# Unread matmuls in a fused attention and feed-forward kernel: other counts, other places

### Which function is being tuned?

```python
# attention, 16 heads of 8 channels
qkv = x @ qkv_w + qkv_b
attn = softmax(einsum('bnhd,bmhd->bhnm', q, k) * scale)
out = einsum('bhnm,bmhd->bnhd', attn, v).reshape(b, n, c) @ proj_w + proj_b
# feed-forward, hidden size 512; tlin(x, w, s) = einsum('bsi,oi->bso', x, w) * s
h = silu(tlin(x, w1)) * tlin(x, w2)
h = gelu(tlin(h, h1)); h = gelu(tlin(h, h2))
ffn = tlin(h, w3)
# the layer
x = x + layernorm(attention(layernorm(x)))
x = x + layernorm(ffn(layernorm(x)))
```

### What was edited?

The unread matmuls behind the first v go from 11 to 23. In body 0, six behind every fourth step become four at another step of each four, and two more where no weights are left to turn; the turning and splitting of the weights moves by two steps. A new function, `stay_busy`, waits for the bank of a coming fill and issues unread matmuls into it: six ahead of the gate and up products (u = 34) and six ahead of the first h2 product (u = 3), in every body that has those products.

```diff
-        BUSY_FIRST = {8: 8, 24: 2, 34: 11}
+        BUSY_FIRST = {8: 8, 24: 2, 34: 23}
...
+            def stay_busy(b, name, n):
+
+                bank = begin(b, name)
+                for _ in range(n):
+                    nc.tensor.matmul(bank, qkvp[:, 0, :P], qkvp[:, 0, :], start=True, stop=True)
...
-                if b == 0 and u % WEIGHT_STEP == 0 and u // WEIGHT_STEP < TURNED:
+                if b == 0 and u % 4 == 1:
+                    pe.wait_ge(w_lo, min(u // WEIGHT_STEP, TURNED) + 1)
+                    keep_busy(4)
+                if b == 0 and u % WEIGHT_STEP == 2:
                     n = u // WEIGHT_STEP
-                    turn_weights(n, list(turned_weights())[n][0])
-                if b == 0 and u % 4 == 3:
-                    if u // WEIGHT_STEP < TURNED:
-                        pe.wait_ge(w_lo, u // WEIGHT_STEP + 2)
-                    keep_busy(6)
+                    if n < TURNED:
+                        turn_weights(n, list(turned_weights())[n][0])
+                    else:
+                        keep_busy(2)
...
+                if u == 34 and valid(b - 1):
+                    stay_busy(b, "up0", 6)
                 if 35 <= u < 43 and valid(b - 1):
...
+                if u == 3 and valid(b - 2):
+                    stay_busy(b, "h2_0", 6)
                 if isinstance(b, int):
                     early(b, u)
...
-                if isinstance(b, int) and b == 0 and u % WEIGHT_STEP == 1 and u // WEIGHT_STEP < TURNED:
+                if isinstance(b, int) and b == 0 and u % WEIGHT_STEP == 3 and u // WEIGHT_STEP < TURNED:
```

### What does the profiler show before the change?

How to read it: one execution, slowest core, us unless ns; L and a number is a source line. 1 busy time by engine, 2 the same in 40 slices (tenths; PEclk the granted TensorE clock), 3 DMA queues, 4 the chain that set the end, 5 groups by cost and what they waited for, 6 DMA issues and landing times. The chain is left out here.

```text
span 1546.6 us, 25110 instructions
## 1 busy us (share of the span) xinstructions
PE 1399.4 (90%) x7292; PEld 696.2 (45%) x7292; DVE 1137.0 (74%) x1967; ACT 984.3 (64%) x1654; POOL 489.0 (32%) x617
## 2 busy tenths in 40 slices
PE   6998999999999999999999999999989999998774
PEld 3443444444444444444444444444444444443443
DVE  3565878787887878787887878797887878685432
ACT  0353566767676775767676776777676776766332
POOL 2100223334233333334233333334332333222223
PEclk8698999999999998999999999999999999998978
DMA  5012120203121121203121121203121121200000
GB/s 129 12 37 33 30 39 23 38 15 60 19 50 28 38 35 28 38 14 59 18 48 28 37 36 29 37 14 59 18 52 24 38 35 31 34 21 15 12 0 14
DMA packets 54324, 51.15 MB, mean 33 GB/s; under 512 B 10232, under 2 KB 36216, under 8 KB 54264
## 3 DMA queue, kind: packets, MB, share of 16 engines
q1 hardware_dynamic: 54272, 50.50, 17.2%
HBM read 11.61 MB, written 4.19 MB: 10 GB/s over the span
## 5 line engine op out<-in xcount | busy, mean ns | idle before, releaser
L818 DVE TENSOR_REDUCE maxes<-s_ps 128x2 f32<-128x1024 f32 x506 | 615.3, 1216 | 262.0 <-PE s_ps L527 261.8
L657 ACT ACTIVATE probs<-sT_ps 128x512 f32<-128x512 f32 x1024 | 555.4, 597 | 345.7 <-PE sT_ps L508 343.7
L508 PE MATMUL sT_ps<-q_rows,k_rows 26*128 26x512 f32 x1024 | 280.1, 511 | 25.3 <-ACT probs L657 25.2
L540 PE MATMUL o_ps<-probs,v_cols 128*16 128x512 f32 x2048 | 287.3, 635 | 3.9 <-DVE o_group L696 3.7
L527 PE MATMUL s_ps<-k_rows,q_rows 24*128 24x512 f32 x1012 | 262.6, 515 | 18.3 <-DVE maxes L818 10.0
L508 PEld LDWEIGHTS sT_ps<-q_rows,k_rows 26*128 26x128 f32 x1024 | 105.0, 187 | 357.8 <-issue 215.0
L412 PE MATMUL fill_ps<-hid_a,h1T 128*128 128x512 f32 x768 | 227.9, 424 | 22.7 <-DVE hid_a L702 14.2
L412 PE MATMUL fill_ps<-hid_a,h2T 128*128 128x512 f32 x768 | 236.2, 426 | 6.2 <-ACT pre L567 4.7
L412 PEld LDWEIGHTS fill_ps<-hid_a,h1T 128*128 128x128 f32 x768 | 133.9, 192 | 86.4 <-issue 32.9
L412 PEld LDWEIGHTS fill_ps<-hid_a,h2T 128*128 128x128 f32 x768 | 135.3, 194 | 54.9 <-issue 22.5
L567 ACT ACTIVATE pre<-fill_ps,sh 128x512 f32<-128x512 f32 x128 | 88.0, 688 | 98.4 <-PE fill_ps L412 97.0
(11 more groups left out here) (100 smaller groups left out, 1588.3 us busy)
## 6 DMA issues: line engine op xcount, KB each, us to landing
q_rows<-q_split SPq DMA_DIRECT2D x256, 48.0 KB
k_rows<-k_split SPq DMA_DIRECT2D x256, 48.0 KB
o_chan<-o_group SPq DMA_DIRECT2D x256, 32.0 KB
x_in<-in_L_attn_x SPq DMA_DIRECT2D x16, 256.0 KB, 2.9
x_res<-in_L_attn_x SPq DMA_DIRECT2D x16, 256.0 KB, 3.3
out_x<-y_out SPq DMA_DIRECT2D x16, 256.0 KB, 3.3
q_rows<-max_rows SPq DMA_DIRECT2D x128, 8.0 KB
gated<-in_L_ffn_h_w SPq DMA_DIRECT2D x1, 1024.0 KB, 8.4
```

The source lines that it names most:

```text
L508: nc.tensor.matmul(sT_ps[:, sT_bank(u), :], k_rows[strip, g, P * kt:P * kt + P], q_rows[strip, g, :], start=True, stop=True).then_inc(sT_d ...
L540: last = nc.tensor.matmul(o_ps[32 * i:32 * i + 2 * D, :], v_cols[:, kt, 4 * g + i, :], probs[:, t % 2, i, :], start=(kt == 0), stop=(kt == 3))
L657: nc.scalar.activation(probs[:, t % 2, i, :], sT_ps[:, sT_bank(u), :], ACT.Exp, scale=SCALE).then_inc(exp_done, 1)
L818: nc.vector.reduce_max(maxes[:, g % 2, qt, i:i + 2], banks, AX.X).then_inc(max_done, 1)
```

### How fast was the old version?

| | before |
|---|---|
| time, median of 3 | 1549.9 us |
| the profiled execution: time, span | 1548.38 us, 1546.6 us |
| TensorE busy | 1399.4 us, 90% |
| VectorE busy | 1137.0 us, 74% |
| ScalarE busy | 984.3 us, 64% |
| GpSimd busy | 489.0 us, 32% |
| mean granted TensorE clock | 0.939 |
| row maximum on VectorE, mean of one | 1216 ns |

### What did the forecast say?

TensorE was taken to set the steady bodies' end, VectorE close behind, so its clock decides. Start -9, gate -16, h2 +4 and first body -3 sum to -24 us: 1526 us, range 1503 to 1544.

### What happened to the run time?

Run time went down by 2.9%.

The changed kernel takes 1502.28 us (median of 4 runs, 1499.78 to 1504.87), against 1548.55 us (median of 4 runs, 1542.6 to 1550.69) for the kernel before: a ratio of 0.9707, interval 0.9673 to 0.9741.

The account below looks back on a forecast made before the run.

Parts of the forecast that it names:

- The first body: Body 0: 74 unread matmuls for 96 and less half clock around 105 to 157 us, -3 us.
- The start: Behind the first v: twelve more matmuls fill the 3.05 us wait for the keys and avoid half clock, -9 us.
- The steady bodies: Six matmuls at the gate's 1.56 us wait remove most low-clock stretches, -16 us; six before h2, +4 us.
- The six ahead of the h2 product: Before the first h2 product: they meet a 1.38 us exponentials wait, less in other bodies, so cost +4 us.
- The strongest way to a slower kernel: Clock falls as before, six before h2 delay attention outputs about 0.8 us in 16 bodies: some 1562 us; slower 0.08.

### Why was the prediction wrong?

The prediction was -24 us, the kernel is 46 us faster. The direction held. One term, the first body's, was missized by far; the start's came out near in the trace of the whole change, but filling the gap alone gains nothing that can be told; and that of the steady bodies came out near by luck.

**Main cause.** The largest part of the gain, about half, is the first body's new arrangement: fewer unread matmuls in it, and the unread matmuls and the turning and splitting of the weights at other steps. With it alone the kernel took 1525.13 us for 1546.86 (22 of the 46 us, ratio 0.985); with its places but the old count of 96 matmuls it still took 1528.52 us, 17 us faster, so the places matter more than the 22 matmuls left out. The clock did not give it: with this part alone the executions had on average 170 us at half clock, 22 of the kernel before 176, and between two traces with some 40 us at half clock each, the way from first to third v is 147.4 us with it and 165.6 us without it. In one tile of body 0 at full clock, turning to turning of weights takes 3.89 us for 5.51: 0.46 us by two matmuls fewer, the other 1.16 us by order. The turned weight's way over ScalarE and VectorE now runs under the attention outputs, where before TensorE waited 0.55 us for it, and the plain scores no longer wait 0.47 us for VectorE's row maxima. That tile gained much; over seven of them at full clock order gives 4.9 us and the smaller count 2.0 us (38.90, 34.01 and 32.04 us). The second cause is the half clock: about 69 us for 189 us of the profiled executions. In the steady bodies and at the end the six matmuls ahead of the gate and the six ahead of the first h2 product, together and without the rest, remove most of it and are worth 13 us (1533.36 us for 1546.0). The two early parts together give 26 us (1520.21 us), and 26 + 13 leave some 7 of the 46 us, no more than the intervals allow.

**The first body, said to give -3 us. This is the step that failed.** The term named 74 unread matmuls for 96 and some less half clock, and put the move to other steps at nothing, without a reason. Even the count was priced low: at the 0.246 us that the prediction itself took for one, 22 matmuls are 5.4 us. The kernel with this part alone was 22 us faster (13 to 33), and in the trace of the whole change the way from the start of body 0 to the third v is 14.4 + 8.0 = 22.4 us shorter, some of it by the half clock at the start. What the step missed is that the unread matmuls were themselves behind a wait: for eight of the eleven turned weights TensorE waited 0.3 to 1.1 us until the weight was split, and in the tiles without weights the lump of six left TensorE waiting 0.5 us for the exponentials in the tile's other half (tile 4.88 us before, 3.96 us after with the same count). Those waits stood in the trace of before: from first to third v 4.6 us for split weights and 3.5 us for the exponentials, which with this part alone are 2.0 and 0.5 us.

**The start, said to give -9 us by filling a 3.05 us gap.** The gap went, the score pairs stayed 1.31 us apart instead of 2.30, and body 0 began 8.4 us earlier: right in the trace of the whole change. Not in the sum is that the twelve added matmuls overfill the gap: the first scores start 6.75 us behind v for 5.54. And filling the gap alone gained nothing that can be told (1544.66 for 1546.86 us, interval on both sides of 1): in its trace the clock fell again in the first body, and the steady bodies were 6 us longer. Nor does the gap by itself make a long half clock: with a gap of 3.01 us in place, one execution of the kernel with the new places and 96 matmuls was back at full clock after 3 us, while in the kernel before it took 37 us. So the saving at the start is less certain than the prediction's sum made it.

**The steady bodies, said to give -16 + 4 us.** They gave -10.3 us, close to the -12, but by another way, so that the match is luck. The prediction took 1.7 us for each half-clock stretch behind the gate, in 13 bodies. With the six ahead of the gate alone those stretches went from most bodies and the kernel took 1543.06 us, no gain that can be told, though its executions had on average 40 us less at half clock. In two traces the gate product starts equally far behind the scores, and 1.02 us of lead at the next scores are 0.36 us one step later, where TensorE waits 0.52 us for ScalarE. What did pay are the bodies with more at half clock than that one stretch. Windows over one body each, two of the kernel before, then one of the kernel after (the clock is third from the end):

```profile
530.60:619.90 89.30, 83.88 (x441) 40.65 (x441) 70.14 (x123) 61.49 (x104) 30.51 (x39) 0.92 0.18 33
...
707.50:793.30 85.80, 80.39 (x441) 39.62 (x441) 70.19 (x124) 61.74 (x104) 30.52 (x39) 0.98 0.19 34
```

```profile
755.30:840.80 85.50, 82.26 (x454) 41.34 (x453) 70.18 (x123) 61.65 (x104) 30.56 (x39) 1.00 0.19 35
```

A body of the kernel before with one short stretch is 0.3 us longer than a body of the kernel after with none, added matmuls included; one with three stretches, 14 us at half clock, is 3.8 us longer. Before, four of the 13 were of 87.5 us or more; after, nine of the 13 are of 85.5 us or less. The six ahead of the h2 product, said to cost 4 us, cost nothing where this was looked at: 4.97 us from scores to scores with and without them. Alone they made the kernel 8 us faster (1539.2 us).

**The end** was left out of the sum; it is 3.6 us shorter, and 3.7 us with only the six matmuls ahead of the gate and the six ahead of h2.

**The strongest way to a slower kernel**, half clock as before and outputs delayed, did not happen: most stretches at half clock went, and the added matmuls left no delay where the two places were looked at.

### What carries over to other kernels?

Work inserted to keep an engine busy is itself an instruction in program order: look first at what it waits for and what waits for it, since moving it behind other useful work gave about 17 of the 46 us here, more than leaving out 22 of 96 matmuls did. A stretch at half clock costs only what no other engine takes back at the next meeting point, so price it at that point and not over its own length. When the clock differs from run to run, judge a part by timed runs; to tell order from clock in a trace, compare stretches with the same time at half clock.

### What did the runs show of the hardware?

The granted clock is a large part of the spread between runs of one and the same kernel. In 22 executions of the kernel before, the spans went from 1530.7 us (mean clock 0.954, so 141 us at half clock) to 1552.5 us (0.936, 199 us), and a straight line through them gives 0.35 us of span, give or take 0.02, for each us at half clock. Thirteen executions on another chip give 0.38, give or take 0.02. The Trainium skill ("TensorE: Matmul & The Clock Gate", Terms) puts the penalty at the throttled time times the missing share of the clock, 0.5 us for each us. The runs give less. The stretch behind the gate gives less still: some 3.4 us at half clock put the next scores 1.02 us back and those a step later 0.36 us. The measurement decides: in this kernel, where ScalarE takes part of the lead back, the Trainium skill's figure was too high.

Nor is the line's slope the price of a stretch that a change removes. The whole change has 120 us less at half clock in its profiled execution, which at 0.35 would be 42 of the 46 us; but the first body's arrangement alone gave 22 us with hardly less half clock, and the six ahead of the gate alone took away 40 us of it, 14 us by the line, for a gain that can't be told from none.

That the same instructions behind the same gap were at half clock for 3 us in one execution and for 37 us in another was not expected. The same page of the Trainium skill says in Part 1 that the monitor of the clock runs free of the kernel's start, so that transitions differ from run to run. The traces agree that they differ, here in how long the half clock lasts; what decides between 3 and 37 us here was not settled.
